# Two more matrix products of a state-space layer done with seven half-size products, with partial sums kept in PSUM

### What is the reference?

```python
def _selective_scan(u, delta, A, Bp, Cp):
    delta_A = exp(einsum('blr,dr->bld', delta, A))
    delta_B_u = einsum('blr,dr->bld', delta, Bp) * u
    def step(carry, inp):
        xs, ds = carry
        dA_t, dBu_t, u_t = inp
        xs = dA_t * xs + dBu_t
        ds = ds + u_t * xs
        return ((xs, ds), (xs, ds))
    ...
    x_c = einsum('bld,dr->blr', xs_seq, Cp)
    return (x_c, ds_seq)
...
u, z = split(layernorm(x) @ W_in.T)
u = silu(conv3(u) + conv_b)
delta = softplus(u @ W_dt.T)
x_c, d_acc = _selective_scan(u, delta, -exp(A_proj), B_proj, C_proj)
x = x + layernorm((x_c * z * d_acc) @ W_out.T)
x = x + layernorm(layernorm(x) @ W[idx] + b[idx])      # one of eight, by gumbel argmax
```

### Which lines change?

In blocks 3 to 7 the A and B products are also done with seven half-size products, one pair of tiles of A and then the same pair of B ("E" tiles). The stage so has 16 steps of seven products of eight 128x256 matmuls. GpSimd forms the sums of delta (`dl_forms`), VectorE forms the sums of the A and B weights in the phase of blocks 0 and 1, and they are stored (tiles "V" and "X") and read back: seven 512 KB tiles where four were read. In all three Winograd stages some of the seven products now accumulate into the same PSUM bank; ScalarE copies the bank out between them (four copies for a step), VectorE adds twice, and products of neighbouring steps are interleaved. In these blocks the scans run over a whole pair of tiles and both sequences at once (1024 columns), with the carry put into the first column by small operations and the decay set to zero there. Z products lead into stage K, and loads and stores of h and x are placed anew.

```diff
+        if ph == 0 and tag == "B" and j % 2 == 1:
+            out += [("V", j - 1), ("V", j), ("X", j - 1), ("X", j)]
         if ph == 1 and tag == "D" and j % 2 == 1 and j >= 3:
             out += [("S", j - 3), ("S", j - 2)]
         if ph == 1 and (tag, j) == ("B", 0):
...
+    if ph >= 2:
+        out += [("Q", e) for e in range(28)] + [("E", e) for e in range(56)]
+        out += [("Z", 0), ("Z", 1)]
...
+FORM_AT = {"S": 0, "G": 16, "V": 32, "X": 48}
+FORM_PH = {"S": 1, "G": 1, "V": 0, "X": 0}
+def su(it, i):
+    return 32 * (it - 3) + i
+def su_step(i):
+    if i in (0, 8, 24):
+        return ((i, 1), (i, 2), (i, 5), (i, 6))
+    return ((i, 1), (i - 1, 7), (i, 2), (i, 5), (i - 1, 4), (i, 6), (i - 1, 3))
+def su_rest(i):
+    return ((i, 7), (i, 4), (i, 3))
...
-            def q_product(it, p, i):
-                u, x = q_pair(it, p), 7 * q_pair(it, p)
-                if i == 1:
-                    if p == 0:
-                        e.wait_ge(v_conv, 32 * it + 32)
+            def product(it, i, x):
+                u, lead = su(it, i), i in (0, 8, 24)
+                if x == 1:
+                    if i < 3:
+                        e.wait_ge(v_conv, 32 * it + 2 * (13 + i) + 2)
+                    elif i == 25:
+                        e.wait_ge(v_z, 16 * it + 3)
                     else:
-                        e.wait_ge(a_s1, u - 1)
-                elif p > 0 and i in (2, 3, 5):
-                    e.wait_ge(v_q, 4 * (u - 1) + {2: 1, 3: 3, 5: 4}[i])
-                d, k = p // 2, {1: 0, 2: 0, 3: 1, 6: 1, 5: 2, 7: 2, 4: 3}[i]
-                n = N[it - 1, "Q", 7 * d + (k if p % 2 == 0 or k == 3 else 4 + k)]
-                if i in (1, 3, 5) or (i == 4 and p % 2 == 0):
+                        e.wait_ge(a_s[4], u - 2)
+                elif x == 2:
+                    if i == 25:
+                        e.wait_ge(v_z, 16 * it + 4)
+                    elif i >= 3:
+                        e.wait_ge(v_11, u - 2)
+                elif x == 6:
+                    e.wait_ge(a_s[1], u + 1)
+                elif x == 7:
+                    e.wait_ge(a_s[2], u + 1)
+                elif x == 4:
+                    e.wait_ge(a_s[3], u + 1)
+                elif x == 3:
+                    e.wait_ge(v_22, u + 1)
+                tag, i0 = ("Q", 0) if i < 8 else ("E", 8) if i < 24 else ("K", 24)
+                d, y = divmod(i - i0, 2)
+                tile = 5 if x == 4 else 3 * y + {1: 0, 2: 0, 5: 1, 7: 1, 6: 2, 3: 2}[x] + (
+                    y if x in (6, 3) else 0)
+                n = N[it - 1, tag, 7 * d + tile]
+                if x in (1, 5, 6) or (x == 4 and y == 0):
                     wait_weights(e, n)
-                half = {1: 0, 2: 1, 3: 0, 6: 1, 5: 0, 7: 1, 4: p % 2}[i]
+                half = y if x == 4 else int(x in (2, 6, 7))
                 w = wslot(n)[:, half * HT:(half + 1) * HT]
-                dst = bank(q_bank(p, i))[:, Q_HALF[i] * T:(Q_HALF[i] + 1) * T]
-                src, o = {1: (ud[it], 0), 2: (ud[it], 2 * T), 3: (ud[it], 3 * T),
-                          5: (act[1], 0), 7: (act[1], T),
-                          6: (act[1], 2 * T), 4: (act[1], 3 * T)}[i]
+                b, o = 2 * su_set(i) + int(x in (2, 3, 5)), T * int(x in (3, 5))
+                dst = bank(b)[:, o:o + T]
                 for k in range(8):
-                    if p == 0 and i < 4:
-                        e.wait_ge(a_u, 16 * it + 2 * k + (1 if i == 1 else 2))
-                    elif p == 0 and i == 6:
-                        e.wait_ge(g_t, 8 * (it - 3) + k + 1)
-                    c = e.matmul(dst, w[:, k * 128:(k + 1) * 128],
-                                 src[:, k * 2 * NW + o:k * 2 * NW + o + T],
-                                 start=(k == 0), stop=(k == 7))
-                c.then_inc(pe_q, 1)
...
+                    if lead and x == 1:
+                        if i == 0:
+                            e.wait_ge(a_u, 16 * it + 2 * k + 1)
+                        else:
+                            e.wait_ge(a_ln if i == 8 else a_xh, 8 * (it - 3) + k + 1)
+                    elif lead and x == 2 and i == 0:
+                        e.wait_ge(a_u, 16 * it + 2 * k + 2)
+                    elif lead and x == 5:
+                        if i == 8:
+                            e.wait_ge(g_d, 4 * (8 * (it - 3) + k) + 4)
+                        else:
+                            e.wait_ge(g_t if i == 0 else g_tx, 8 * (it - 3) + k + 1)
+                    if x < 4:
+                        src = pair((ud[it], dl[it], xh[it])[(i >= 8) + (i >= 24)], k)
+                        at = {1: 0, 2: 2 * T, 3: 3 * T}[x]
+                    elif i < 8 or i >= 24:
+                        src = pair(act[1], k) if i < 8 else xhf[k]
+                        at = {5: 0, 7: T, 6: 2 * T, 4: 3 * T}[x]
                     else:
-                        src = xhf[k]
-                        if p == 0 and i == 6:
-                            e.wait_ge(g_tx, 8 * (it - 3) + k + 1)
-                    c = e.matmul(dst, w[:, k * 128:(k + 1) * 128], src[:, o:o + T],
-                                 start=(k == 0), stop=(k == 7))
-                c.then_inc(pe_k, 1)
+                        src = pair(dl[it], k) if x == 5 else dlf[k]
+                        at = {5: T, 7: 0, 6: T, 4: 2 * T}[x]
+                    c = e.matmul(dst, w[:, k * 128:(k + 1) * 128], src[:, at:at + T],
+                                 start=(k == 0 and x in (1, 2, 5)),
+                                 stop=(k == 7), skip_group_check=True)
+                c.then_inc(pe_s, 1)
...
+                for i in range(8 if ph >= 2 else 0):
+                    if i in (2, 4, 6):
+                        ff_tile(it - 1, i // 2 - 1)
+                    if i in (1, 3, 5, 7):
+                        h_tile(it - 1, i // 2)
+                    for unit_, x in su_step(i):
+                        product(it, unit_, x)
                 if ph >= 2:
+                    for unit_, x in su_rest(7):
+                        product(it, unit_, x)
                     ff_tile(it - 1, 3)
...
+                    for q in ((0, 1), (), (2,), (3,), (4,), (5,), (6,), (7,))[p]:
+                        n = N[ph, "Z", q]
+                        wait_weights(e, n)
+                        z_unit(it, 2 * q, n)
+                        z_unit(it, 2 * q + 1, n)
+                    for unit_, x in su_step(24 + p):
+                        product(it, unit_, x)
+                if ph >= 2:
+                    for unit_, x in su_rest(31):
+                        product(it, unit_, x)
...
+            def sum_22(it, i):
+                u, f = su(it, i), su_sum(i)
+                e.wait_ge(a_s[3], u + 1)
+                e.tensor_tensor(f[:, 3 * T:4 * T], bank(2 * su_set(i) + 1)[:, T:2 * T],
+                                f[:, 3 * T:4 * T], op=ALU.add).then_inc(v_22, 1)
+            def sum_11(it, i):
+                f = su_sum(i)
+                e.wait_ge(pe_s, su_done(it, i, 3))
+                e.wait_ge(a_s[2], su(it, i) + 1)
+                e.tensor_tensor(f[:, 0:2 * T], bank(2 * su_set(i) + 1), f[:, 0:2 * T],
+                                op=ALU.add).then_inc(v_11, 1)
+            def dbu_pair(it, p):
+                u, q = su(it, 9 + 2 * p), 8 * (it - 3) + p
+                f = su_sum(9 + 2 * p)
+                e.wait_ge(v_11, u + 1)
+                e.wait_ge(a_s[4], u + 1)
+                e.tensor_tensor(f, f, pair(ud[it], p), op=ALU.mult).then_inc(v_dbm, 1)
+                e.wait_ge(v_dbm, q + 1)
+                e.wait_ge(g_fx, 2 * q + 2)
+                e.tensor_tensor(firsts(f), firsts(f), tm4[:, p % 2 * 4:p % 2 * 4 + 4],
+                                op=ALU.add).then_inc(v_fx, 1)
+            def xs_pair(it, p):
+                q = 8 * (it - 3) + p
+                e.wait_ge(v_fx, q + 1)
+                e.wait_ge(a_xh, q)
+                e.wait_ge(g_xst, 32 + q)
+                e.tensor_tensor_scan(xsm[:, :], su_sum(8 + 2 * p), su_sum(9 + 2 * p), 0.0,
+                                     op0=ALU.mult, op1=ALU.add).then_inc(v_xsm, 1)
+            def t_pair(it, p):
+                q = 8 * (it - 3) + p
+                e.wait_ge(v_xsm, q + 1)
+                e.tensor_tensor(su_sum(9 + 2 * p), pair(ud[it], p), xsm[:, :],
+                                op=ALU.mult).then_inc(v_tm, 1)
+            def d_pair(it, p):
+                q, f = 8 * (it - 3) + p, su_sum(9 + 2 * p)
+                if p == 0:
+                    e.wait_ge(v_r0, 1)
+                    e.wait_ge(v_dst, 16 + it - 1)
+                e.wait_ge(v_tm, q + 1)
+                e.tensor_tensor(firsts(f), firsts(f), dst[:, 4 * p:4 * p + 4],
+                                op=ALU.add).then_inc(v_fy, 1)
+                e.wait_ge(v_fy, q + 1)
+                e.tensor_tensor_scan(pair(ud[it], p), restart, f, 0.0,
+                                     op0=ALU.mult, op1=ALU.add).then_inc(v_dm, 1)
...
             def z_mult(it, m):
```

(219 more changed lines are left out.)

458 lines of the change are left out of this document (186 added, 272 removed).

### What did one profiled run look like?

How to read it: one execution, slowest core, us unless ns; L and a number is a source line. 1 busy time by engine, 2 the same in 40 slices (tenths; PEclk the granted TensorE clock), 3 DMA queues, 4 the chain that set the end, 5 groups by cost and what they waited for, 6 DMA issues and landing times.

```text
span 2582.5 us, 43592 instructions; the slowest of 8 cores (2573.9 to 2582.5 us)
## 1 busy us (share of the span) xinstructions
PE 2515.0 (97%) x14912; PEld 1457.9 (56%) x15088; DVE 1550.2 (60%) x2346; ACT 601.7 (23%) x838; POOL 580.2 (22%) x996
## 2 busy tenths in 40 slices
PE   7999999999999889999999999999999999999998
PEld 5544444446444436745767457764667546675474
DVE  6305664236557656577665776668665676656665
ACT  6542110004321003410044001430024200242002
POOL 2101222102022104043040420314112240222302
PEclk9999999999999999999999999999999999999999
DMA  9997769953586664777737676475855758457460
GB/s 217 222 219 189 199 138 191 203 136 58 155 277 187 172 215 167 231 243 179 262 121 245 200 226 213 137 263 163 255 190 161 249 148 284 150 180 245 149 219 33
DMA packets 146858, 496.80 MB, mean 192 GB/s; under 512 B 18772, under 2 KB 18772, under 8 KB 144596
## 3 DMA queue, kind: packets, MB, share of 16 engines
q1 hardware_dynamic: 133828, 453.63, 54.5%
q0 software_dynamic: 12816, 40.38, 10.6%
HBM read 458.27 MB, written 75.52 MB: 207 GB/s over the span
## 4 chain that ended last, share of the span: by engine, by line
PE 86%; DVE 5%; DMA 3%; issue 2%; ACT 1%; POOL 1%; SPq 1%; DVEq 0%; ACTq 0%; POOLq 0%
PE ps L810 17%; PE ps L797 17%; PE ps L722 9%; PE ps L759 9%; PE ps L565 7%; PE ps L836 7%; PE ps L778 5%; PE ps L680 5%; PE ps L823 5%; PE ps L611 4%; DMA wr<-s_w 1%; DVE xs L1031 1%; DMA h<-x 1%; DVE xs L1034 1%; ACT xs L1607 1%
## 5 line engine op out<-in xcount | busy, mean ns | idle before, releaser
L810 PE MATMUL ps<-act,wr 128*128 128x512 bf16 x1512 | 345.9, 379 | 2.4 <-DVE h L1051 1.1
L797 PE MATMUL ps<-act,wr 128*128 128x512 bf16 x1499 | 344.2, 379 | 2.4 <-DMA wr<-s_w 0.5
L1746 POOL TENSOR_SCALAR sm<-sm 128x1 f32<-128x1 f32 x129 | 34.2, 265 | 1133.9 <-DVE sm L983 1130.1
L1267 DVE TENSOR_TENSOR db<-ps,act 128x512 f32<-128x512 f32 x128 | 88.5, 692 | 325.2 <-PE ps L810 324.9
L810 PEld LDWEIGHTS ps<-act,wr 128*128 128x128 bf16 x1536 | 150.3, 98 | 182.6 <-issue 1.6
L797 PEld LDWEIGHTS ps<-act,wr 128*128 128x128 bf16 x1536 | 150.1, 98 | 180.8 <-issue 0.5
L722 PE MATMUL ps<-act,wr 128*128 128x256 bf16 x2240 | 251.4, 273 | 0.0
L836 PE MATMUL ps<-xnT,wr 128*128 128x512 bf16 x1024 | 234.8, 382 | 13.6 <-DMA wr<-s_w 13.5
L680 PE MATMUL ps<-xnT,wr 128*128 128x258 bf16 x2000 | 233.0, 273 | 14.6 <-DVE xs L1034 10.9
L1710 ACT ACTIVATE ps<-ps 128x512 f32<-128x512 f32 x128 | 74.5, 582 | 724.2 <-PE ps L797 724.2
L722 PEld LDWEIGHTS ps<-act,wr 128*128 128x128 bf16 x2240 | 217.9, 98 | 29.9 <-issue 0.6
(11 more groups left out here) (175 smaller groups left out, 3338.3 us busy)
## 6 DMA issues: line engine op xcount, KB each, us to landing
wr<-s_w SPq DMA_DIRECT2D x440, 512.0 KB, 6.4
wr<-s_f SPq DMA_DIRECT2D x160, 512.0 KB, 6.2
s_w<-wr SPq DMA_DIRECT2D x80, 512.0 KB, 9.1
wr<-wst POOLq DMA_DIRECT2D x64, 512.0 KB, 11.9
h<-x SPq DMA_DIRECT2D x32, 512.0 KB, 8.7
s_f<-wr SPq DMA_DIRECT2D x32, 512.0 KB, 4.9
o<-h SPq DMA_DIRECT2D x31, 512.0 KB, 3.5
h<-wst SPq DMA_DIRECT2D x11, 1024.0 KB, 8.3
```

Of the source, the lines that this page charges most:

```text
L797: i = e.matmul(bank(A_BANK[j % 3]), wt(n, k), mt(dl[it], k), start=(k == 0), stop=(k == 15))
L810: i = e.matmul(bank(B_BANK[j % 3]), wt(n, k), mt(dl[it], k), start=(k == 0), stop=(k == 15))
```

### How fast was the old version?

| | |
|---|---|
| median of 3 runs | 2582.13 us |
| the profiled execution | 2584.03 us; span of its slowest core 2582.5 us |
| TensorE busy | 2515.0 us (97%), granted clock 0.998 |
| VectorE, ScalarE, GpSimd busy | 1550.2 us (60%), 601.7 us (23%), 580.2 us (22%) |
| DMA | 496.80 MB, 192 GB/s; 54.5% on the hardware queue, 10.6% on the software queue |
| chain that ended last | TensorE 86%, VectorE 5%, DMA 3%, issue 2% |

### Faster or slower?

The kernel now needs 6.0% more time.

The changed kernel takes 2737.68 us (median of 8 runs, 2735.19 to 2741.9), against 2584.2 us before on the same chips: 1.0597 times as long, 95% interval 1.0585 to 1.0609. The forecast was 2542 us. The ratio and the times of the experiments leave out executions in which cores of one half of the chip ran at a lower clock and took longer.

The account below looks back on a forecast made before the run. The prediction took TensorE to bound the kernel: 2582 us, less 72 for fewer A/B products, plus 32 (30 for waits at stage changes, 2 for first-phase sums), gives 2542 us, range 2518 to 2568.

Parts of the forecast that it names:

- What bounds the kernel: Whole kernel: TensorE bounds it where the change acts, busy for 97% of the span and waiting for almost nothing in A/B.
- The gain from fewer products: A/B stage: 896 half-size matmuls take 100.6 us instead of 115.1, 14.5 us less a block, 72 us over five.
- Waits at the changes of stage: Entering and leaving the A/B stage: TensorE waits together 6 us a block, 30 us over five blocks.
- from delta to A: Start of A/B: softplus, GpSimd forms and last normalisation precede the first mid-way copy; 3 us of TensorE waiting.
- from B to C: End of A/B: scans and multiplications precede z multiplications that free two PSUM banks; Z products cover 7 us, 3 stay open.
- The adverse case of the forecast: A/B weight reads need 292 GB/s; at only 222 the stage lasts 132 us, the kernel about 2670; slower had 6%.
- The first phase: Phase of blocks 0 and 1: forming and storing the A and B sums costs 2 us.

### Why was the prediction wrong?

**What bounds the kernel: right.** TensorE was busy for 97% of the span before the change, and its waits are what lengthened the kernel: they rose from 67.5 to 226.8 us.

**The step that failed: the waits, and the clock behind them.** The forecast gave the A and B products 14.5 us less a block and TensorE 6 us more of waiting. In block 4 of the changed kernel TensorE is busy for 1.9 us less and waits 21.7 us more.

**The gain from fewer products: right in kind, too large.** The forecast set 115.1 us for the A and B products against 100.6, 14.5 us less a block. The 115.1 us was the sum of two groups of matmuls whose busy times overlap where TensorE goes from A to B and back; the window of the stage has 109.97 us. The half-size products at full clock took 99.17 us. The gain is 10.8 us a block, 54 us for five blocks, not 72.

**Waits at the changes of stage: named, but undersized, and one was missed.** The forecast gave 3 us from delta to A and 3 us from B to C. In block 4 the first is 1.7 us for GpSimd's last sums and 3.5 us for the first copy, behind the last normalisation; the second is 3.6 us for GpSimd's sums and 1.4 us for a z multiplication behind the scans, besides short ones. A third was not seen at all: the sums of the A/B stage lie in the buffer of the output rows, so ScalarE's first copy in the fourth step of the stage waits for a store that lands 8.7 us after its issue. That cost 4.5 to 6.7 us in four blocks. In block 6 TensorE waited 22.2 us there, but with another buffer for these sums it still waited 15.4 us for weights at the same product, so most of that one belongs to the loads.

**The clock: missed.** The sum had TensorE at full clock throughout. After gaps of 3.5 and 6.7 us the matmuls ran at 1.2 GHz, about 0.23 us each instead of 0.11, and the mean granted clock of the kernel fell from 0.998 to 0.969; over the first matmuls behind each of the two gaps it was 0.50. In block 4 the A/B products were busy for 103.4 us instead of 99.2, and the products of the stage behind it (C and z) for 81.1 instead of 78.2. The Trainium skill, "TensorE: Matmul & The Clock Gate" (What's actually happening), says that the gate follows how busy the array has lately been; the traces agree: the same products with shortened chains were granted 0.985, and with less traffic too 0.989.

**The main cause, shown by runs: chains first, traffic second.** With the three chains shortened (another buffer for step 11, the last normalisation after the first copies, one more z pair ahead of the first C product) and the same traffic, the kernel took 2668.5 us, 69 us less than 2738; this is gaps and half clock together, and 57 us of it lie in blocks 3, 4, 5 and 7, which had lost 81 us by the change. With the chains shortened and 24 instead of 56 tiles loaded for the A/B stage it took 2619.9 us, another 49 us less. With the traffic reduced alone it took about 2701 us, 36 us less. (The kernels with fewer tiles leave part of the product out; their matmuls, copies and scans are as many.) So the chains are worth 69 to 81 us and the traffic 36 to 49 us; each hides part of the other.

**Block 6: an addition that the forecast had no term for.** It takes 56 us more, and 40 us of that are two waits, 22.2 and 17.7 us, behind two loads of 127 rows of x after which the DMA engines are busy for only 10% and 12% of 7 us. With the chains shortened the two still took 34.7 us, and with 24 tiles a stage as well the block was 31 us shorter. With the traffic reduced alone 28 of the 36 us came from this block, and 2 us from blocks 3, 4, 5 and 7 together. So more tiles a stage cost little by themselves except where the loads falter. The kernel before meets the same two loads without a wait. That the short row count slows the loads is read from their order in the trace; no run changed it.

**The adverse case of the forecast: half right.** It said that the 292 GB/s which the weights of the stage ask for might not be had, and that the time would be 2670 us at 222 GB/s. As long as chains held TensorE up, the stage needed only 262 GB/s. With them shortened it drew 284 GB/s at 96% of the DMA engines' time and TensorE waited 5.4 us for weights: a stage of 109.3 us against 110.5 before the change. With 24 tiles it took 103.8 us, so the traffic eats 5.5 us, about half of the 10.8 us that the products give. The Trainium skill, "HBM Reference" (Specifications (TRN2)), gives about 358 GB/s for a core when both of a pair stream; no whole stage here came near that, though single stretches of 10 us showed more (374 GB/s in block 5 of the changed kernel). What kept the stage near 284 GB/s wasn't separated.

**The first phase: 2 us forecast, 21 us measured.** Before block 2 starts, VectorE waits for a load of x that is issued behind stores in the same queue and lands 12.8 us later, TensorE waits 15.9 us for VectorE, and the granted clock from 422 to 619 us is 0.96. Without forming and storing the sums, in the kernel with shortened chains and fewer tiles, the time was 2606.0 us instead of 2619.9: 14 us. Leaving them out of the changed kernel brought block 2 forward by 12 us, not 21, and its two executions, 2739.3 and 2726.4 us, don't settle the total on a chip where the kernel before is some 10 us slower.

**What is left.** With chains, traffic and the sums of the first phase out, the kernel is at 1.0062 times the one before (1.0021 to 1.0103), though its A/B stage is 6.6 us a block shorter. The stage of the C and z products (84.0 us against 77.4) and that of the delta products (66.8 against 64.6) give it back, and block 6 is still 12 us longer. The waits behind it are named in the trace, but no run took them away.

### What carries over to other kernels?

A product with fewer multiplications asks more of everything around it: more weight tiles, more sums on slower engines, more copies. Where a stage is filled to 97%, trace the last input of each new stage and each reused buffer to its release, stores included, and add the operations up one by one; a gap costs more than itself where the clock falls behind it: here sixteen matmuls behind a gap of 6.7 us took 3.4 us, where they take 1.7 us at full clock. Check the bytes of a stage against what the same trace shows over a whole stage, not over its best 20 us, look for stretches in which the loads of the kernel before falter and count how long its filled slots last there after the change, and take the busy time of interleaved matmuls from a window, not from the sum of their groups.

### What did the runs show of the hardware?

In this trace a scan is not as cheap as a multiplication of the same size: 2.28 us for 1024 columns on VectorE against 1.28 us. The Trainium skill, "DVE: opcode table, instruction layouts, handler registers and perf-mode slots" (6. Datapath and trigger behaviour), says that the built-in scan runs at half throughput; the trace agrees roughly, with 1.8 times the multiplication. Merging four scans of 256 columns (0.74 us each where the state came from x) into one saves 0.7 us.

In block 6 a single issue of a load on the sync queue took 9.8 us, and the next store landed 16.7 us after its own. The kernel before has such a pause in the same block (12.9 us for two issues) without any wait of TensorE, as its ring of weights covers it; the changed kernel lost 56 us in that block. In both kernels the pause comes right behind a load of 127 rows of x (508 KB), of which only this block has two; the two loads of 128 rows at the same place of block 5 landed in 5.8 us (median). Behind the shorter loads the DMA engines of the changed kernel are busy for 10% and 12% of 7 us. Whether a load of 127 rows is what holds the others up was not tried. These are the rows of the changed kernel's sync queue:

```profile
2127.42 9.76 SPq L2220 DMA_DIRECT2D wr<-s_f  x1
...
2141.06 1.70 SPq L2181 DMA_DIRECT2D o<-h  x1
```
